# A graph layer on one core: clearing the padding rows and making the single units' tables at the head of the opening step instead of at its tail

## The edit

The two calls leave `opening` for a function of their own, `listing`, and `begin_node`, which runs in the head of a step, calls that in the opening step. `begin_node` gains one test of the schedule (`plan.opening()`); the one in `pay` stays, around the rest of `opening`. No other engine's code is touched.

```diff
-            def opening():
+            def listing():
 
                 padding()
                 tables()
+
+            def opening():
+
                 dve.wait_ge(S["tab"], 1)
                 dve.wait_ge(S["bp"], 32)
                 rows_in(0, 0, 1, 2, 1)
...
                 with plan.during("pair"):
                     pair_in()
+                with plan.opening():
+                    listing()
```

## What the kernel has to compute

```python
xn = _layernorm(x, axis=-1)
x = x + _L0_gnn_ref(xn, edge_index, ...) + _L0_mix_ref(xn[None], ...)[0]
x = x + _L0_ffn_ref(_layernorm(x, axis=-1)[None], ...)[0]
```

## The kernel as it stood

| | |
|---|---|
| median of 3 runs | 2553.2 us (2552.99 to 2556.0) |
| the profiled execution | 2553.87 us, its span 2551.9 us |
| TensorE busy | 2140.8 us (84%) |
| GpSimd busy | 1777.2 us (70%) |
| VectorE busy | 1103.1 us (43%) |
| ScalarE busy | 768.7 us (30%) |
| DMA over the span | 424.97 MB, mean 167 GB/s |

### Profiler output for the unedited kernel

How to read it: one execution, slowest core, us unless ns; L and a number is a source line. 1 busy time by engine, 2 the same in 40 slices (tenths; PEclk the granted TensorE clock), 3 DMA queues, 4 the chain that set the end, 5 groups by cost and what they waited for, 6 DMA issues and landing times.

```text
span 2551.9 us, 61074 instructions
## 1 busy us (share of the span) xinstructions
PE 2140.8 (84%) x13164; PEld 1654.9 (65%) x13165; DVE 1103.1 (43%) x4278; ACT 768.7 (30%) x1954; POOL 1777.2 (70%) x1786
## 2 busy tenths in 40 slices
PE   0888666777999999999999999999999956389979
PEld 0444445555777777777777777777777733277868
DVE  8555444344454444444444444444444322222321
ACT  4344222222333323332333233333323201022323
POOL 1477577777777777777777777777777777557720
PEclk9999678888999999999999999999999976699989
DMA  8333344444656665666566656655665553778844
GB/s 264 98 105 107 100 117 118 117 117 150 188 159 179 189 182 159 180 182 187 157 183 184 185 157 182 184 170 166 189 182 164 167 144 107 243 222 273 266 108 134
DMA packets 273733, 424.97 MB, mean 167 GB/s; under 512 B 76425, under 2 KB 202185, under 8 KB 272938
## 3 DMA queue, kind: packets, MB, share of 16 engines
q0 software_dynamic: 94880, 231.75, 33.1%
q1 hardware_dynamic: 172058, 183.19, 22.3%
q10 hardware_dynamic: 6384, 6.42, 0.7%
HBM read 380.74 MB, written 40.48 MB: 165 GB/s over the span
## 4 chain that ended last, share of the span: by engine, by line
PE 41%; issue 20%; POOL 14%; DVE 10%; DMA 6%; DVEq 5%; ACT 1%; SPq 1%; POOLq 1%; ACTq 0%
POOL region L709 10%; PE p_agg L1729 6%; PE p_y L1966 5%; DMA region<-xn_d,idx_s 5%; PE p_h L1922 4%; PE p_y L1928 3%; PE p_h L1955 3%; PE p_agg L1766 3%; PE p_h L2053 3%; POOL out_rows L737 2%; DVEq L171 2%; PE p_a L2084 2%; POOL slot_d L728 2%; PE p_t L1769 1%; PE p_h L2118 1%
## 5 line engine op out<-in xcount | busy, mean ns | idle before, releaser
L709 POOL DMA_INDIRECT region<-xn_d,idx_s x1566 | 1500.4, 958 | 593.0 <-issue 455.8
L1729 PE MATMUL p_agg<-region,winhot 128*32 128x258 f32 x3168 | 317.4, 423 | 101.0 <-DMA region<-xn_d,idx_s 91.5
L1158 DVE TENSOR_TENSOR late<-late,p_agg 128x258 f32 x218 | 92.2, 423 | 545.6 <-issue 357.7
L1966 PE MATMUL p_y<-region 128*128 128x256 f32 x1280 | 293.5, 382 | 0.0
L1766 PE MATMUL p_agg<-part_s,placehot 96*128 96x258 f32 x528 | 183.9, 431 | 127.5 <-DVE part_s L1223 103.9
L1729 PEld LDWEIGHTS p_agg<-region,winhot 128*32 128x32 f32 x3168 | 119.4, 116 | 251.5 <-issue 195.7
L1966 PEld LDWEIGHTS p_y<-region 128*128 128x128 f32 x1280 | 239.9, 190 | 47.6 <-issue 16.6
L888 ACT ACTIVATE work<-p_h,b1s_s 128x128 f32<-128x128 f32 x384 | 109.8, 368 | 505.4 <-PE p_h L1922 505.4
L1955 PE MATMUL p_h<-wkv_s,region 128*128 128x256 f32 x960 | 229.3, 389 | 1.7 <-issue 1.7
L1928 PE MATMUL p_y<-w2s_s,work 128*128 128x256 f32 x768 | 203.7, 390 | 0.0
L1955 PEld LDWEIGHTS p_h<-wkv_s,region 128*128 128x128 f32 x960 | 177.4, 191 | 40.3 <-issue 19.1
(11 more groups left out here) (302 smaller groups left out, 3192.3 us busy)
## 6 DMA issues: line engine op xcount, KB each, us to landing
region<-in_w1p SPq DMA_DIRECT2D x60, 1024.0 KB, 7.2
region<-in_w2p SPq DMA_DIRECT2D x60, 1024.0 KB, 6.9
region<-xn_d,idx_s POOLq DMA_INDIRECT x1566
rows_s<-slot_d SPq DMA_DIRECT2D x40, 258.0 KB
region<-in_x SPq DMA_DIRECT2D x7, 896.0 KB, 12.8
xn_d<-region ACTq DMA_DIRECT2D x7, 896.0 KB, 4.1
rows<-in_x SPq DMA_DIRECT2D x49, 128.0 KB
xnr_s<-xn_d SPq DMA_DIRECT2D x49, 128.0 KB
```

Source lines behind the costliest of these rows:

```text
L709: pool.indirect_dma_start(out=ring[b][:, u, 0:D], out_offset=None, in_=xn_d, in_offset=IND(ap=idx_s[:, b, u:u + 1], axis=0)).then_inc(s_ro ...
L1729: m = mm(p_win[j * WIN:(j + 1) * WIN, :], winhot[:, b % 2, PARTS[j][r], :], ring[b][:, PARTS[j][r], :], start=r == 0, stop=r == len(PARTS[ ...
L1966: m = mm(p_y[:, h, :], hid2_s[:, j, h * P:(h + 1) * P], w2p_s[0][:, j, :], start=j == 0 and h == 0, stop=j == KF - 1, skip_group_check=True)
```

## Timing with the edit

Change in run time: -0.65%.

The changed kernel takes 2539.44 us, median of four runs (2534.02 to 2541.28), beside 2554.6 us for the kernel before in the same comparison (four runs, 2552.99 to 2556.52). The ratio is 0.9935 with a 95% interval from 0.9921 to 0.9949: 13 to 20 us less, where 16.35 us less (a time of 2537.0) were forecast. The profiled execution took 2541.11 us, its span is 2539.1 us; TensorE's mean granted clock is 0.924, before it was 0.923.

What follows compares the result with a forecast made beforehand. GpSimd's gathers bound the kernel until 2209.9 us, then SyncE's chain of loads up to unit 2's row block. Terms: -22.55 + 5.6 + 0.6 = -16.35 us from the median 2553.2, forecast 2537.0 us, range 2530 to 2545.

Steps and rivals of the forecast that it cites:

- The pace and its end: GpSimd's gathers, 958 ns each, set the pace until 2209.9 us; its 15.14 us standstill after the opening step's gathers would go.
- The shift of 22.55 us: VectorE's padding memset and signal padi move from 2185.90 to 2163.35, behind the head's index copy; 20.5 with a code fetch.
- The cover of the 6.16 us: VectorE's moved instructions in the opening step's head cost nothing, since TensorE idles 6.60 us for group 3's gather.
- a sign of being wrong: TensorE's group 3 of the opening step starting later than 2184 would show the prediction wrong.
- rival (c): Gathers and loads hamper each other, TensorE waits 6.60 us three times, no gain: 2553 to 2556; chance 0.05.
- TensorE ready ahead of unit 2's rows: TensorE's work before unit 2 ends at 2208.4, 8 us ahead of the rows at 2216.3, so the row block decides.
- The sharing term of 5.6 us: SyncE's loads, sharing DMA with gathers throughout, give back 5.6 us before unit 2's rows; bounds 0 and 7.0.
- The way by bytes: Sizing of the sharing: 8.47 MB in SyncE's queue at 0.258 MB/us take 32.8 us against 25.8, 7.0 us more.
- The way by a constant sum of both queues: Sizing of the sharing: 15.14 us more of gathers, 1.57 MB at 0.373 MB/us, cost SyncE's loads 4.2 us more.
- The 0.6 us for the heads: VectorE's added test and jump in step heads cost 0.3 us in two single-unit steps; bounds 0 and 4.2.
- rival (b): The head's new jump costs VectorE 2.09 us a step, GpSimd waits for idx_s; slower, 2560; chance 0.03.
- rival (d): Half comes: loads share worse and two heads pay in full, -9.3 us, 2544; chance 0.13.

Runs made afterwards that it cites:

- e5: Kernel before with a second copy of padding and tables in the head that signals nothing; 2549.99 us, ratio 0.9990.
- e7: Kernel before, unchanged, measured again as the experiments were; 2555.45 us, ratio 1.0013.
- e8: Kernel after, unchanged, measured again; 2538.6 us, ratio 0.9949 to the kernel before.
- e3: Kernel after with the last tile's first 4 MB of weights issued one by one behind the last single step's row loads; 2526.18 us, ratio 0.9887.
- e6: Kernel after with the same 4 MB of weights moved one place, right behind unit 2's row block; 2527.63 us, ratio 0.9914.
- e9: Kernel after with the listing's new test taken out of the head, into another branch of an existing test; 2537.73 us, ratio 0.9940.
- e4: Kernel before with the last tile's first 4 MB of weights issued behind the last single step's row loads; 2541.48 us, ratio 0.9964.
- e10: e3 with the listing's new test taken out of the head as in e9; 2521.7 us, ratio 0.9889 to the kernel before.
- e11: e3, unchanged, measured again; 2525.79 us, ratio 0.9893 to the kernel before.

## Afterwards

### Why the prediction was right, and which terms were off

**The pace and its end: right.** GpSimd without waits over 0.3 us until well past 2209.9, its 15.14 us gone, the gather at 956 ns.

**The shift of 22.55 us: right.** The memset lies 0.45 us behind the index copy, to the hundredth what was taken from the tests of the tail; the other bound, a fetch of code at that place, didn't occur. Counted from the last scatter it moved from +14.60 (2185.90 - 2171.30) to -7.86 (2160.93 - 2168.79), 22.46 us. The first row loads moved by 24.82 - 2.51 = 22.31 us.

**The cover of the 6.16 us: right in its effect**, shown by e5, where group 3 starts 10.72 us after the last scatter (10.91 in the kernel before). In the kernel after it starts at 2183.25, under the 2184 that had been set as a sign of being wrong; but counted from the last scatter that is 14.46 us, 3.5 us later than before, where the sign stood at 12.7 (2184 - 2171.30). The listing is not the reason: the start is released by the landing of the gather, after 9.04 us of waiting, and lies at 14.19 to 14.92 us in the seven kernels whose weight loads move ahead, at 10.72 to 11.23 us in the other six. So rival (c)'s mechanism, loads that hold up gathers, is there, once and with 3.5 us. It cost nothing here, since the next step's group 0 came 2.78 us later (21.21 for 18.43), inside the 3 us allowed for it.

**TensorE ready ahead of unit 2's rows: right.** 2206.48 against the forecast 2208.4; the rows were used at 2217.27 against 2216.3, and the order of the two decided as said. Counted from the last scatter it is 37.69 us against 37.1, and 48.48 against 45.0: the rows were 3.5 us later than forecast, of which the early last scatter hides 2.51.

**The sharing term of 5.6 us: mis-sized, and its bound of 7.0 too low.** Measured 22.46 - 13.52 = 8.94 us. The step that failed is "I take 5.6 us, the middle". The way by bytes had been nearly right: the queue held 0.257 MB/us, and the list grew by 30.47 - 23.41 = 7.06 us, its 7.0. The way by a constant sum of both queues, 4.2 us, pulled the value down. The sum did hold (7.70 + 3.24 MB in 30 us, 0.365 MB/us), but unit 2's rows don't wait for a share of the sum; they stand in line behind 4 MB in the queue that the gathers slow down. What neither way had is the slow end of the stretch: by its rates the way by bytes makes it 25.8 us before and 32.8 after, and it took 30.8 (2202.5 to 2233.30) and 39.8 (2177.5 to 2217.27). Of that difference the block's own way from issue to use is 1.73 us, 10.58 (2217.27 - 2206.69) in place of 8.85; in these 10 us q1 moved no more than 0.61 MB. In the second pair of executions, e7 and e8, the same term is 22.65 - 12.79 = 9.86 us. e3 and e6 show that the line is the cause: with the 4 MB out of the way the wait is gone, whichever way the bytes are sent.

**The 0.6 us for the heads: mis-sized in the profile, for another reason than the term named.** The stretch behind unit 2's rows grew by 3.28 us, inside the bound of 4.2; from e7 to e8 it grew by 5.82, above it. TensorE's waits for ScalarE there are 2.50 and 2.20 us, where the kernel before had 2.09 and, in its next step, 0.89. But e9 has the long passages without the new test, and e3 has the test and only one long passage out of the six. What the test itself adds is seen in the short passages: 2.12 us in the head of the last single step, 1.94 before. That is up to 0.2 us a step. The passages of steps two to six are 2.48 us longer in all than before (3.21 of the 5.82 from e7 to e8), most of it in the third and fourth; why they are long there, and where the rest of the stretch is lost, is open.

The rule of the Trainium skill (Runtime: NRT & Kernel Launch, section Instruction fetch mechanics), that a taken branch out of the loaded code stalls for a fetch, would fit the two lengths of one and the same passage, about 2.1 and 4.2 us, but that the long ones are such stalls no run here shows. What it was cited for, a price on every step, no run shows either: rival (b)'s waits on idx_s stay at 0.3 us at the longest up to 2229 us.

**The sum: right in part by luck.** The terms as measured give -22.46 + 8.94 + 3.28 = -10.2 us for this execution, six short of the forecast's -16.35 and near the -9.3 of rival (d); from e7 to e8 they give -22.65 + 9.86 + 5.82 = -7.0. The medians fell by 15.2 us in the first comparison and, by e8's ratio, 13.0 us (0.0051 x 2552.2) in the second. Two terms were too small, by 3.3 and 2.7 us. What closes part of the gap is the stretch ahead of the last scatter, shorter by 2.51 us in this pair and by 4.50 from e7 to e8, which no term of the prediction had; the rest is the difference between single executions and medians (the kernel after ran between 2534 and 2541 us). So the mechanism was right, and the forecast time of 2537.0 stood nearer to the median, 2.4 us, than its terms deserve.

### What to carry to other kernels

When a signal is moved forward, follow what the released queue sends up to the first transfer that somebody really waits for, and size the stretch by the bytes that stand in line ahead of that transfer at the rate that this queue gets beside the others, with the transfer's own way on top (8.85 to 10.58 us here, for 129 KB). If big loads that nobody needs soon stand ahead of it, moving them behind by one place can be worth nearly as much as the earlier start: here 11.0 us (2538.6 to 2527.63) on top of some 14. When two executions are compared, count from an event just ahead of the change: by absolute times two terms here looked better than they were. And where an engine waits for two signals in turn, measure both moves together; each alone showed next to nothing here.

### What was not expected of the hardware

- **Issuing on a crowded queue.** A DMA that SyncE issues in 0.4 us takes up to 7.44 us when much is queued ahead of it (L576 at 2187.85; 4.14 us before, beside fewer gathers), and the instructions behind it wait so long. Without the 4 MB ahead of it (e3, e6) L489 takes 0.42 us, with them 3.13.
- **A small block with few bytes beside it.** Unit 2's 129 KB took 10.58 us from issue to use, though q1 moved only 0.61 MB in these 10 us (in 1,120 packets, so small ones) and q0 1.22 MB. Why is not shown.
- **Two lengths of the same passage.** The head of a single step on VectorE costs about 2.1 or about 4.2 us. In the first single step it was long, 3.96 to 4.29 us, in all nine profiles with the 4 MB of own weights ahead of unit 2's rows or right behind them, and 1.93 to 2.11 us in the four where these loads come late (e3, e4, e10, e11): there it goes with what the DMA queues hold at that time. In the third step both lengths occur with these loads late (4.10 us in e3, 2.69 in e4), so this isn't the whole of it.
